# Early-fusion transformer layer: the end of the first inner norm, its transposes and the first layer moved by one slot

**Profile.** How to read it: one execution, slowest core, us unless ns; L and a number is a source line. 1 busy time by engine, 2 the same in 40 slices (tenths; PEclk the granted TensorE clock), 3 DMA queues, 4 the chain that set the end, 5 groups by cost and what they waited for, 6 DMA issues and landing times.

```text
span 1463.3 us, 32157 instructions
## 1 busy us (share of the span) xinstructions
PE 1329.3 (91%) x12106; PEld 788.0 (54%) x12170; DVE 1204.2 (82%) x2378; ACT 928.3 (63%) x2028; POOL 742.8 (51%) x964
## 2 busy tenths in 40 slices
PE   5998589999999999999999999999999999999781
PEld 3887335555555555555555555555555555555341
DVE  6775698788989898989899898989898989888334
ACT  2454137766766767767676767676776766766761
POOL 4453223355555646464646555656555555634541
PEclk8999799999999999999999999999999999999995
DMA  6200661503333333333333324141423333330000
GB/s 237 98 34 9 71 74 20 65 9 45 44 39 50 40 49 40 50 39 50 40 50 38 51 28 57 17 58 19 59 30 45 45 39 50 40 49 3 7 6 5
DMA packets 59633, 65.83 MB, mean 45 GB/s; under 512 B 20312, under 2 KB 58200, under 8 KB 58456
## 3 DMA queue, kind: packets, MB, share of 16 engines
q1 hardware_dynamic: 59048, 62.59, 29.1%
q10 hardware_dynamic: 432, 1.20, 0.2%
HBM read 13.38 MB, written 2.90 MB: 11 GB/s over the span
## 4 chain that ended last, share of the span: by engine, by line
PE 68%; DVE 18%; ACT 6%; issue 5%; POOL 2%; DMA 1%; SPq 0%; ACTq 0%; POOLq 0%; DVEq 0%
PE PS L1230 17%; PE PS L1192 15%; PE PS L1207 13%; DVE NM L862 9%; PE PS L1242 4%; PE PS L1210 4%; ACT PT L671 3%; PE PS L1320 2%; PE PS L1328 2%; PE PS L1373 1%; DVE NP L862 1%; DVE S L885 1%; DVE YC L888 1%; PE PS L1350 1%; DVE OT L876 1%
## 5 line engine op out<-in xcount | busy, mean ns | idle before, releaser
L671 ACT ACTIVATE PT<-PS 128x392 f32<-128x392 f32 (+3 forms) x1408 | 685.1, 523 | 239.9 <-PE PS L1192 231.7
L862 DVE TENSOR_REDUCE NM<-PS 128x1 f32<-128x452 f32 (+4 forms) x1216 | 677.4, 586 | 84.1 <-PE PS L1210 44.6
L1207 PE MATMUL PS<-KA,QA 125*128 125x452 bf16 (+5 forms) x2048 | 487.5, 290 | 38.1 <-DVE NM L862 15.1
L1192 PE MATMUL PS<-QA,KA 128*128 128x392 bf16 (+3 forms) x1344 | 459.8, 345 | 39.1 <-ACT PT L671 38.3
L521 POOL TENSOR_SCALAR_AFFINE_SELECT PT<-PT 128x512 f32<-128x512 f32 (+1 forms) x384 | 255.7, 676 | 251.0 <-ACT PT L671 248.4
L1230 PE MATMUL PS<-PT,VA 128*32 128x196 f32 (+4 forms) x5120 | 306.2, 366 | 0.6 <-POOL PT L521 0.6
L1207 PEld LDWEIGHTS PS<-KA,QA 125*128 125x128 bf16 (+1 forms) x2048 | 186.8, 100 | 151.2 <-DVE NM L862 57.3
L1192 PEld LDWEIGHTS PS<-QA,KA 128*128 128x128 bf16 (+1 forms) x1408 | 142.6, 102 | 217.4 <-ACT PT L671 121.1
L1210 PE MATMUL PS<-MASKB,IDB 128*128 128x128 bf16 (+3 forms) x896 | 225.9, 252 | 0.0
L1230 PEld LDWEIGHTS PS<-PT,VA 128*32 128x32 f32 x5120 | 137.7, 109 | 148.9 <-issue 119.7
L862 DVE TENSOR_REDUCE NP<-PS 128x2 f32<-128x392 f32 (+1 forms) x192 | 112.5, 601 | 30.6 <-PE PS L1210 29.3
(11 more groups left out here) (210 smaller groups left out, 1448.3 us busy)
## 6 DMA issues: line engine op xcount, KB each, us to landing
QA<-Q SPq DMA_DIRECT2D x192, 177.0 KB, 6.4
X<-in_x SPq DMA_DIRECT2D x8, 1176.0 KB, 7.5
KA<-K SPq DMA_DIRECT2D x128, 44.2 KB, 6.8
KA<-K2B SPq DMA_DIRECT2D x64, 44.2 KB, 6.9
MT<-MK SPq DMA_DIRECT2D x64, 44.2 KB, 4.3
out<-OUT SPq DMA_DIRECT2D x16, 160.0 KB
H<-in_txt SPq DMA_DIRECT2D x8, 256.0 KB, 7.5
QA<-NT SPq DMA_DIRECT2D x32, 33.2 KB
```

What stands on the lines that cost most here:

```text
L671: act.activation(PT[j][0:r, e0:e0 + ne, lo - j * P:lo - j * P + w], PS[0:r, ring_bank(S_BANKS, p, slot), 0:ne * w].rearrange("p (e w) -> p ...
L862: dve.tensor_reduce(dst, PS[0:r, ring_bank(M_BANKS, 1 - p, slot), 0:ne * w].rearrange("p (e w) -> p e w", e=ne), AX.X, ALU.max, negate=Tru ...
L1192: pe.matmul(PS[0:r, ring_bank(S_BANKS, p, slot), 0:ne * w], KA[p][:, n, j * P:j * P + r], QA[p][:, h0:h0 + ne, lo:lo + w], start=True, sto ...
L1207: mm = pe.matmul(bank[:, e * w:(e + 1) * w], QA[q][0:P - MROWS, n * EXPERTS + e0 + e, s0:s0 + r], KA[q][0:P - MROWS, n, lo:lo + w], start= ...
```

**Starting point.**

- time, median of 3 runs: 1467.92 us (1465.82 to 1467.97)
- the profiled execution's own time: 1465.51 us
- its span: 1463.3 us
- mean granted TensorE clock: 0.973
- TensorE busy over the span: 1329.3 us (91%)
- VectorE busy: 1204.2 us (82%)
- ScalarE busy: 928.3 us (63%)
- GpSimd busy: 742.8 us (51%)
- chain that ended last: TensorE 68%, VectorE 18%, ScalarE 6%, issue 5%
- one pass, 703.10 to 780.00 us: span: 76.90 us
- TensorE, VectorE, ScalarE busy in it: 73.62, 69.30, 53.94 us

**Computes.**

```python
h = concat([tokens(x), txt], axis=1)            # 16 batches, 708 tokens, 64 wide
h = h + attention(layernorm(h))                 # linear attention, done in an opening stage
# what the main loop computes, for each batch (4 heads, 4 experts, 16 wide):
sx = heads(layernorm(h)); pad = sx == 0
q, k, v = sx @ wq, sx @ wk, sx @ wv
att = softmax(q @ k.T * d ** 0.5 + causal)      # for each head and expert
out = where(pad, 0, att @ v)
gs = softmax(out @ gate_w.T + gate_b)
mixed = sum over experts of out * gs
hn = layernorm(mixed + resid, ln_g, ln_b)       # the first inner norm; its end is what is moved
fx = hn in token order; pm = fx == 0
hx = relu(where(pm, 0, fx @ fc1_w.T + fc1_b))   # the first layer
hx = where(pm, 0, hx @ fc2_w.T + fc2_b)
hx = layernorm(hx + fx, fnorm_g, fnorm_b)       # the second inner norm
h = h + hx * softmax(hx @ fgate_w.T)
```

**Change tried.** The product with the inverse root moves from slot 44 to 45, gain and bias from 45 and 46 to 46 and 47, the transposes (and ScalarE's copy of them) from 50 to 51, the first layer (and its ReLU) from 52 to 53, and VectorE's masking after it from 53 to 54. The second inner norm and the second layer (slot 60) keep their slots.

```diff
-        OUT_LAG, NORM_LAG = 0, 9
+        OUT_LAG, Y_LAG, Z_LAG = 0, 10, 9
...
-        FX_AT, FC1_AT, FC2_AT, Z_AT = 50, 52, 60, 63
+        FX_AT, FC1_AT, FC2_AT, Z_AT = 51, 53, 60, 63
...
-                def inner_norm(name, b, slot, at, src, v, gain, bias, dst):
+                def inner_norm(name, b, slot, at, lag, src, v, gain, bias, dst):
...
-                    if slot == at + NORM_LAG:
+                    if slot == at + lag:
...
-                    if slot == at + NORM_LAG + 1:
+                    if slot == at + lag + 1:
...
-                    if slot == at + NORM_LAG + 2:
+                    if slot == at + lag + 2:
...
-                        inner_norm("y", b, slot, Y_AT, Y[:, :, :], 6, LNG, LNB, ...)
+                        inner_norm("y", b, slot, Y_AT, Y_LAG, Y[:, :, :], 6, LNG, LNB, ...)
...
-                        inner_norm("z", b, slot, Z_AT, Y[:, :, :], 12, FNG, FNB, ...)
+                        inner_norm("z", b, slot, Z_AT, Z_LAG, Y[:, :, :], 12, FNG, FNB, ...)
```

More of the change, by code:

```diff
@@ L990, in iteration @@
                             stage(dve.tensor_tensor(Y[:, :, :], Y[:, :, :], R[:, :, :, :].rearrange("p n t d -> p (n t) d"), ALU.add), "y_in")
-                        inner_norm("y", b, slot, Y_AT, Y[:, :, :], 6, LNG, LNB, FX[:, :, :, :].rearrange("p t n d -> p n t d"))
+                        inner_norm("y", b, slot, Y_AT, Y_LAG, Y[:, :, :], 6, LNG, LNB, FX[:, :, :, :].rearrange("p t n d -> p n t d"))
                         if slot == FC1_AT + RELU_LAG + 1:
@@ L1001, in iteration @@
                             stage(dve.tensor_tensor(Y[:, :, :], Y[:, :, :], FX[:, :, :, :].rearrange("p t n d -> p (t n) d"), ALU.add), "z_in")
-                        inner_norm("z", b, slot, Z_AT, Y[:, :, :], 12, FNG, FNB, FO[:, :, :, :].rearrange("p t n d -> p (t n) d"))
+                        inner_norm("z", b, slot, Z_AT, Z_LAG, Y[:, :, :], 12, FNG, FNB, FO[:, :, :, :].rearrange("p t n d -> p (t n) d"))
                         bf = lambda x: S1[:, x, 0:TILES].rearrange("p (t o) -> p t o", o=1).broadcast_to((P, TILES, HEADS))
```

**After the run.** New time over old: 1.0017, so close to no change.

| | before | after |
|---|---|---|
| time, median | 1465.62 us (12 runs, 1462.35 to 1467.97) | 1467.99 us (12 runs, 1467.08 to 1469.41) |
| ratio to before | | 1.0017, 95% interval 1.0009 to 1.0025 |
| span of the profiled execution | 1463.3 us | 1465.7 us |
| mean granted TensorE clock in it | 0.973 | 0.976 |
| TensorE, VectorE busy | 1329.3, 1204.2 us | 1336.9, 1207.7 us |

A forecast was written before the change was run, and what follows sets the result against it. TensorE was taken to bound the kernel (busy 73.62 of a 76.90 us pass). About 0.15 us saved for each of 15 batches, about 2 us, gave 1465.5 us, range 1458 to 1474 us.

The forecast's parts named there:

- VectorE's wait for the inverse root halves: VectorE idles 0.99 us for GpSimd's inverse root; the slot-45 reduction (0.55 us) was to fill about half of it.
- VectorE then runs 0.5 us ahead: From slot 45 on, VectorE was to run some 0.5 us ahead.
- Little of VectorE's lead reaches the end, 0.15 us a pass: Of at most 0.5 us for each of 15 batches (7 us), 0.15 us each was estimated, about 2 us.
- The transposes and the first layer go behind one more pair of score products at no cost: TensorE's transposes, one slot later than 788.80, still find the affine result ready (near 788.3 us); no work is removed.
- The wait for the root is hardly on the path: TensorE has work in hand through VectorE's wait for GpSimd's root, which totals 11.9 us in twelve batches.
- The strongest way to end slower: First layer nearer the 1.40 us weighted sum: ScalarE and VectorE run dry, TensorE waits later; 0.4 us a batch, 1474 us.
- the outer passes do not change: The outer passes at either end of the kernel were to stay as they were.

**Why the prediction was right or wrong.**

The forecast was 1465.5 us, 2.4 us faster than the three runs of before that it started from (1467.92 us). Over twelve runs each, the kernel went from 1465.62 to 1467.99 us, slower by 2.4 us or 0.17% (ratio 1.0017, interval 1.0009 to 1.0025). That the time lies inside the range says little: the range held both signs, and the sign was wrong.

In each slot TensorE makes a score product for VectorE's row maximum, into one of three PSUM banks in turn, so it must wait until VectorE has read the bank of three slots earlier. The main cause: TensorE's transposes and its first layer used to fill the time in which TensorE would have waited for those row maxima, and one slot later they no longer do. The change has two halves with opposite effects. With VectorE's three steps moved alone, the kernel took 1461.29 us, a ratio of 0.9964 to before. With the transposes and the first layer moved alone, it took 1475.06 us, 1.0057. In passes free of the collision that the last section describes, the first half is worth -0.20 us and the second +0.57 us, together within 0.01 us of the +0.38 us by which each steady pass grew (76.65 and 76.91 us in turn became 77.03 and 77.29). The two totals hold the collision as well: VectorE's move takes it away, and with the TensorE half alone seven of twelve passes had it, at some 0.58 us each.

Point by point:

- *VectorE's wait for the inverse root halves.* Right: 0.99 to 0.51 us in the pass read, 11.9 to 6.1 us over 900 us.
- *VectorE then runs 0.5 us ahead.* Only for some slots. The bias step moved to where it overlaps GpSimd's cast of the projection and takes 0.84 us in place of 0.54. At the next large step, the product at slot 49, 0.19 us of lead were left.
- *Little of VectorE's lead reaches the end, 0.15 us a pass.* For this half the size was nearly right, by luck: it was taken as a small share of 0.5 us, but only 0.19 us of lead was left, and it came through nearly whole, 0.18 us at the weighted sums with VectorE's steps moved alone. TensorE counts as busy in nearly the whole stretch, yet its row-maximum products follow VectorE's pace between slots 51 and 54.
- *The transposes and the first layer go behind one more pair of score products at no cost: the change removes no work, and the input is still ready.* This is the step that failed. Their input was ready. What mattered is what TensorE does meanwhile. Around slots 47 to 49 VectorE now has large steps of other work between its maxima (0.51 and 0.84 us ahead of the maximum of slot 48, 0.88 us ahead of that of slot 50), the three score banks fill, and the score products of slots 51 and 53 must wait for these two maxima. In the kernel before, the transposes (0.33 us from start to next start) and the first layer (0.72 us) stand just ahead of those products. Behind them, 0.24 and 0.43 us of waiting come open, and 0.10 us that slot 54 waited before goes. The sum put this at nothing; it is +0.57 us a pass.
- *The wait for the root is hardly on the path.* Right before: in the pass read, the chain that ended last stays on TensorE. After the change it goes through the root in that pass, and TensorE's share of the whole chain fell from 68 to 60%. With VectorE's steps moved alone it is 69%.
- *The strongest way to end slower: the first layer next to the weighted sum leaves ScalarE and VectorE without work.* The sign was right, and its 0.4 us a batch is close to the 0.38 us measured, but by luck, since the mechanism was another. Both before and after, TensorE goes on 1.33 us after the start of the weighted sum (791.74 to 793.07 and 794.03 to 795.36), and no time is lost behind it. All 0.40 us of that pass are lost ahead of it.

Either of the two moves on TensorE is enough for the whole loss, and they do not add up. With VectorE's steps moved and the transposes alone one slot later the kernel took 1467.94 us, since TensorE then waited for the maximum in slot 51 and 0.25 us more for ScalarE's copy of the transposes. With the first layer alone one slot later it took 1468.09 us, since TensorE waited in slot 53 and the first layer came behind that wait. With neither it took 1461.29 us.

The twelve steady passes lost 3.9 us between the two profiled executions, but the spans differ by 2.4 us, because the last three passes, where the pipeline runs out, were 1.6 us shorter after the change. Some 1.2 us of that is chance in the profile before: near 1406 us TensorE ran for 3.5 us at a granted clock of 0.52, about half. When the same kernel was run again the clock there was 1.00, and the last three passes took 190.6 in place of 191.8 us.

The medians of many runs differ by the same 2.4 us, and there this one trace explains nothing. After the change, and in all four variants, the medians are 1.5 to 2.3 us lower against before than their steady passes say. For example, with VectorE's steps moved alone the passes gave 3.1 us and the medians 5.3. In that variant the last three passes give another 1.1 us (189.5 against 190.6 us), so the forecast's *the outer passes do not change* does not hold there. The collisions of the last section, which only before and the variant with TensorE's steps alone have, lengthen before too; its two traces show one and two of them. How many a usual run has was not measured. The time ahead of the first steady bias step varied as well, from 325.5 to 328.6 us over eight traces, and by 1.1 and 1.5 us between two traces of one kernel. So 1 to 2.5 us of each of these differences stay open.

**What to carry to other kernels.**

An independent piece of work on an in-order engine does more than take its own time: it fills the wait of whatever stands behind it. Before moving such a piece later because its input comes late, look at the instruction that moves ahead of it, and ask whether its bank or input will be ready that much earlier. Split a change that moves a producer and its consumer together. Here the producer's half alone shortened a pass of 76.8 us by 0.20 us, the consumer's half alone lengthened it by 0.57 us, and the consumer had not needed to move: with the producer's half alone its input was still ready at the old slot, some 0.1 us before the transposes started (786.27 and 786.36 us).

**What the runs showed of the hardware that was not expected.**

A step of VectorE and one of GpSimd that start within 0.03 us of each other end in one of two ways, and it differs from pass to pass of one run. In the kernel before, the bias step (L905, two operands in SBUF) starts with GpSimd's cast (L574). VectorE's rows, first of the pass shown so far and then of the next:

```profile
787.40 0.54 DVE L905 TENSOR_TENSOR FX<-YC,W3S 128x384 f32<-128x384 f32 x1
...
788.27 0.51 DVE L949 TENSOR_TENSOR QR<-QR,Q 128x354 f32<-128x354 f32 x1
...
864.25 0.87 DVE L905 TENSOR_TENSOR FX<-YC,W3S 128x384 f32<-128x384 f32 x1
...
865.46 0.77 DVE L949 TENSOR_TENSOR QR<-QR,Q 128x354 f32<-128x354 f32 x1
```

GpSimd's rows of the same two moments:

```profile
787.38 0.93 POOL L574 TENSOR_SCALAR Q<-QR 128x354 bf16<-128x354 f32 x1
...
864.23 0.50 POOL L574 TENSOR_SCALAR Q<-QR 128x354 bf16<-128x354 f32 x1
```

Either GpSimd is held up (0.93 in place of its median of 0.49 us) and VectorE is not, or the reverse (0.87 us), and then VectorE's next such step is held up too (0.77 for 0.51 us). Together that is 0.59 us, and the pass is longer by as much (77.50 us where its neighbours of the same kind take 76.91). The change made this even: the cast then starts 0.05 us behind VectorE's L949 and takes 0.83 us, the bias step starts 0.39 us behind the cast and takes 0.83 or 0.84 us in every steady pass, and the collision with its two outcomes is gone.

The Trainium skill, "SBUF — State Buffer", section "Who interferes with whom", says that a VectorE instruction with two SBUF inputs contends with a GpSimd instruction that reads SBUF, and that "Issue order, not op shape, decides who blocks." The trace agrees on the pair and on the one-sidedness. That the order decides could not be seen here: in both outcomes the cast's record starts 0.03 us ahead of the bias step's (13 passes in each trace of before, three of the 26 with the slow bias step). The loser is held up 0.33 to 0.44 us, somewhat less than the winner's whole 0.50 to 0.54 us.
